# A planned kernel with its filler products taken out, but for one first group of seven

### What does this kernel compute?

```python
x = u                                              # (4, 512, 128)
x = x + 0.5 * (layernorm(x) @ sign(w).T)           # layer 0
x = x + ssm(layernorm(x))                          # layer 1: complex diagonal scan over 512 steps,
                                                   #   y = h @ C.T + xn @ D.T
x = x + 0.5 * (layernorm(x) @ sign(w).T)           # layer 2
x = x + 0.5 * moe(layernorm(x))                    # layer 3: 8 experts, top 2, width 176, and a shared one
x = x + linear_attention(layernorm(x))             # layer 4: 16 heads of 8, elu + 1
x = x + 0.5 * moe(layernorm(x))                    # layer 5: the weights of layer 3 again
```

### What does the change do?

`FILL` becomes 0, so no gap gets a filler. `WARM` goes from six products at 1.3 us of the plan's clock to seven at 1.4, costed at 0.43 us each where it was 0.22. (A gap ahead of `WARM` got three more products before; that is gone also.) What the plan does with the real steps is written as before, but it no longer gives banks to fillers, and TensorE's first group takes longer in its clock.

```diff
-FILL = 0.55
+FILL = 0.0
...
-WARM = [(1.3, 6)]
+WARM = [(1.4, 7)]
 PRODUCT_US = 0.22
+FIRST_PRODUCT_US = 0.43
+FIRST = 6.6
...
-        todo[me], before[me], begin[me], rank[me] = ({TENSOR: Cost(products * PRODUCT_US)}, [("warm", i)], [("warm", i)]), [], start, -1e3
+        todo[me], before[me], begin[me], rank[me] = ({TENSOR: Cost(products * FIRST_PRODUCT_US)}, [("warm", i)], [("warm", i)]), [], start, -1e3
...
-            if spare:
-                j, products = spare[-1], int((at - engine_free[TENSOR]) * FILL / PRODUCT_US)
+            product = FIRST_PRODUCT_US if engine_free[TENSOR] < FIRST else PRODUCT_US
+            products = int((at - engine_free[TENSOR]) * FILL / product)
+            if spare and products > 1:
+                j = spare[-1]
                 order[TENSOR].append((None, "warm", (warmed, products)))
                 bank_of[None, ("warm", warmed)] = (j, turns[j])
                 turns[j] += 1
-                bank_free[j] = engine_free[TENSOR] + products * PRODUCT_US + 2.5 * HOP[TENSOR]
+                bank_free[j] = engine_free[TENSOR] + products * product + 2.5 * HOP[TENSOR]
```

### What did one profiled run look like?

How to read it: one execution, slowest core, us unless ns; L and a number is a source line. 1 busy time by engine, 2 the same in 40 slices (tenths; PEclk the granted TensorE clock), 3 DMA queues, 4 the chain that set the end, 5 groups by cost and what they waited for, 6 DMA issues and landing times.

```text
span 175.2 us, 4316 instructions
## 1 busy us (share of the span) xinstructions
PE 162.6 (93%) x1454; PEld 123.0 (70%) x1454; DVE 141.9 (81%) x534; ACT 115.5 (66%) x220; POOL 92.5 (53%) x165
## 2 busy tenths in 40 slices
PE   6996789788999979999999999999999999999992
PEld 2592436575577857877588889678877886878891
DVE  0599999999899999974799993599848996868770
ACT  3766140165695559899979696667796588489181
POOL 2063186977622635780770298637944764852600
PEclk9999889999999999999999999999999999999998
DMA  5970000000000000000000000000000010110011
GB/s 147 343 313 7 0 0 4 0 0 0 6 2 0 2 4 0 6 0 0 4 0 0 4 0 4 2 0 4 0 2 4 0 32 4 60 34 0 11 55 60
DMA packets 5317, 4.86 MB, mean 28 GB/s; under 512 B 432, under 2 KB 4784, under 8 KB 5296
## 3 DMA queue, kind: packets, MB, share of 16 engines
q1 hardware_dynamic: 5152, 4.37, 7.6%
q10 hardware_dynamic: 144, 0.22, 0.3%
HBM read 3.54 MB, written 1.05 MB: 26 GB/s over the span
## 4 chain that ended last, share of the span: by engine, by line
PE 66%; DVE 19%; POOL 7%; issue 5%; ACT 2%; DVEq 0%; POOLq 0%
PE bank L765 9%; PE bank L738 9%; PE bank L718 9%; PE bank L703 4%; PE bank L784 4%; PE bank L750 4%; PE bank L637 4%; DVE stats L1151 3%; PE bank L684 3%; PE bank L756 3%; PE bank L646 3%; PE bank L807 2%; DVE x L1172 2%; PE bank L707 2%; PE bank L822 2%
## 5 line engine op out<-in xcount | busy, mean ns | idle before, releaser
L1270 DVE SCALAR_TENSOR_TENSOR work<-bank,picked 128x512 bf16<-128x512 f32 (+1 forms) x72 | 42.2, 621 | 3.3 <-PE bank L718 3.0
L930 ACT ACTIVATE work<-bank 128x1024 bf16<-128x1024 bf16 x32 | 32.5, 1030 | 11.2 <-PE bank L738 11.2
L1031 POOL TENSOR_TENSOR work<-grown,picked 128x512 bf16<-128x512 f32 x24 | 24.5, 1040 | 19.3 <-ACT grown L923 10.7
L738 PE MATMUL bank<-ident_b,work 128*128 128x128 bf16 x352 | 26.4, 219 | 1.0 <-DVE work L1270 1.0
L1003 POOL TENSOR_SCALAR rstd<-moments 128x4 f32<-128x4 f32 x24 | 7.0, 292 | 37.3 <-DVE moments L1156 36.9
L738 PEld LDWEIGHTS bank<-ident_b,work 128*128 128x128 bf16 x352 | 21.6, 98 | 6.6 <-DVE work L1270 2.4
L718 PE MATMUL bank<-up_w,xl 128*128 128x512 bf16 (+1 forms) x96 | 26.1, 362 | 0.0
L1151 DVE BATCH_NORM_STATS2 stats<-x 128x6 f32<-128x128 f32 x96 | 21.9, 279 | 4.7 <-DMA x<-in_u 4.6
L892 ACT ACTIVATE xn<-x,rstd 128x128 f32<-128x128 f32 x34 | 14.4, 488 | 16.0 <-POOL rstd L1012 16.0
L765 PE MATMUL bank<-down_w,work 128*128 128x128 bf16 x352 | 24.2, 219 | 0.5 <-ACT work L930 0.5
L765 PEld LDWEIGHTS bank<-down_w,work 128*128 128x128 bf16 x352 | 21.6, 98 | 3.3 <-ACT work L930 0.7
(11 more groups left out here) (125 smaller groups left out, 321.4 us busy)
## 6 DMA issues: line engine op xcount, KB each, us to landing
x<-in_u SPq DMA_DIRECT2D x4, 256.0 KB, 4.9
out<-x SPq DMA_DIRECT2D x8, 128.0 KB, 1.8
pack_up<-in_up SPq DMA_DIRECT2D x1, 704.0 KB, 7.8
pack_down<-in_down SPq DMA_DIRECT2D x1, 704.0 KB, 9.1
pack_ssm<-in_ssm SPq DMA_DIRECT2D x1, 320.0 KB, 6.2
pack_attention<-in_attention SPq DMA_DIRECT2D x1, 256.0 KB, 9.2
pack_moe<-in_moe SPq DMA_DIRECT2D x1, 229.0 KB, 7.8
pack_first<-in_first ACTq DMA_DIRECT2D x1, 216.0 KB, 3.5
```

What stands on the lines that cost most here:

```text
L738: last = nc.tensor.transpose(y[:, P * k:P * (k + 1)], hid[b][:, t, P * u:P * (u + 1)], ident_b[:])
L930: ins = nc.scalar.activation(hidT[b][:, g, 0:E, :], y.rearrange("p (u c) -> p u c", u=E), ACT.Square)
L1031: nc.gpsimd.tensor_tensor(h, g, weights, ALU.mult).then_inc(done["weigh_grown"][POOL][b], 1)
L1270: release(nc.vector.scalar_tensor_tensor(out=h, in0=u, scalar=0.0, in1=weights, op0=ALU.max, op1=ALU.mult), b, "up", n, t, j)
```

### How fast was the old version?

| what | value |
|---|---|
| time, median of 3 | 178.68 us (176.96 to 178.68) |
| the profiled execution's own time | 177.01 us |
| its span | 175.2 us |
| PE busy | 162.6 us (93%), 1454 products |
| DVE busy | 141.9 us (81%) |
| ACT busy | 115.5 us (66%) |
| POOL busy | 92.5 us (53%) |
| filler products | 36: 30 on L646, 6 on L648 |

### What was expected?

VectorE, busy almost without a break to 35 us, would carry the lead: -1.5 + 1.0 + 0.9 = +0.4 us, less about 0.3 us slack, meant no change: 178.7 us, range 175.8 to 182.0.

### Did it help?

The kernel now needs 0.5% less time.

| what | before | after |
|---|---|---|
| time, median (lowest to highest), 4 executions each | 177.82 us (176.79 to 178.68) | 175.70 us (175.50 to 175.75) |
| time over the time before | | 0.995, 95% interval 0.9925 to 0.9974 |
| span of the profiled execution | 175.2 us | 173.8 us |
| filler products | 36 | 7 |

The changed kernel is faster by about half a per cent, clear of the noise; a second series gave 0.9899 (0.9833 to 0.9966).

A forecast was written before the change was run, and what follows sets the result against it.

The forecast's parts named there:

- the two charges: Set against the earlier start: 1.0 us for low clock in the state layer, 0.9 us for a later dip near 35.57 us.
- the start and the carrying of the lead: First turn on TensorE: 2.1 us sooner, less some 0.6 us at the slow rate; about 1.5 us carried on by VectorE.
- the first stretch of low clock: TensorE idle from about 13 to 17 us, state layer's turns and first products at half rate: 1 us of lead lost.
- the second stretch: Dip ahead of 35.57 us, filler near 31.5 us gone: about 1.7 us, chance one half, so 0.9 us.
- The credit for slack: Slack between the streams, claimed to hide about 0.3 us of the +0.4 us sum.
- The level: Whole kernel: the time before the change that the prediction counted from, 178.68 us; forecast 178.7 us.

### Why was the prediction wrong?

The prediction was 178.7 us, no change, within 175.8 to 182.0; measured were 175.70 us and a gain of half a per cent. Its view of the start was right; the two charges that it set against it were too high, and it stood on too high a level.

**The main cause.** The gain comes from TensorE reaching its first real work sooner. The kernel before had 13 filler products in front of the first turn, which could not start until 6.77 us though its data were in SBUF at 4.58; with seven it starts at 4.63. Putting five products back ahead of the turn, and nothing else, took the kernel from 175.46 to 176.94 us on one chip, as long as before the change (176.74 us there). With later fillers that held the granted clock full in both traces, twelve products against seven made 177.49 against 175.43 us (176.66 us without two executions at 178.54), and the two traces stay 1.86 to 1.91 us apart from the first turn to the end. Four of the ten executions with twelve took only 175.7 to 176.1 us and were not traced, so the full price is shown for the traced execution and the medians, not for every execution.

**Right: the start and the carrying of the lead.** The prediction had the turn 2.1 us sooner, 0.6 us of that lost to a turn at the slow rate, and 1.5 us left for VectorE, busy almost without a break behind it. Measured: 2.14 us, a turn of 1.09 us instead of 0.60, and 1.66 us at VectorE's first copy, still 1.64 us at 22 us.

**Mis-sized: the first stretch of low clock.** Without fillers TensorE was to idle from about 13 to 17 us, its clock to fall sooner, and the products that feed VectorE to run at half rate; this was charged 1.0 us. The stretch came as described, earlier and longer: half rate from about 16 to 23 us, where the kernel before had it from 20 to 23.6. In the trace it made VectorE wait 0.55 us once; the lead fell from 1.64 to 1.01 us and was back at 1.38 us at the next scan. In a second profiled execution the stretch was about half as long, and VectorE did not wait. With fillers over 0.8 of the later gaps the clock stayed full, the span was 173.4 us and not 173.8, and the median was the same, 175.46 us in both. So the term is 0.4 us at most. Most of the slow work lay beside VectorE's own: VectorE was still doubling its table, started the last doubling at 21.63 us, and took the first slow result at 22.23 us without a wait. The Trainium skill's page "TensorE: Matmul & The Clock Gate", section "Terms", puts the penalty of the time at low clock at about that time multiplied by (1 - K/N), K/N being the share of the clock granted; for the mean granted clock of 0.53 and 0.61 in the windows of 16 to 24 us, some 7 us at half, that gives an estimate of 3.4 us. The measured 0.4 us decides. Such a figure counts what TensorE can lose; here VectorE waited only 0.55 us for it.

**Wrong for this kernel: the second stretch.** With the four filler products near 31.5 us gone, a second drop was to fall on the state layer's products near 35 us, which are on the chain; it was given one chance in two and 1.7 us, 0.9 us in the sum. In the changed kernel's two profiled executions the granted clock is 1.00 from 24 to 160 us. The step was not invented, but about twice too dear: a drop did fall at that place in two kernels with a late start and no later fillers, the changed one with twelve products first (0.67 in 32 to 36 us) and the one before with its three later groups taken out (0.71). VectorE waited 0.84 and 0.81 us for it, and it made 0.8 us of the 1.8 us of span that the twelve products cost. With the early start and the three later groups put back, one execution had a drop at 25.9 us, and VectorE waited 1.09 and 0.78 us. In the traces the place of the drop varies with the start, the fillers and the execution, and its price with the place: at 16 to 23 us it was the cheapest of those seen. What sets the place stays open.

**The credit for slack** between the streams (0.3 us) was a guess without a row, but of the right size: after the first stretch the lead came back by 0.4 us. The kernel with seven products and later fillers, at full clock, shows it too: its first scan is 0.66 us ahead of the changed kernel's (25.02 against 25.68 us), its second only 0.29 us (29.85 against 30.14).

**The level.** The prediction counted from 178.68 us, the median of three of which one, and the profiled execution as well (177.01 us), stood 1.7 us lower. Of 64 further executions of the kernel before, 46 took 175.7 to 177.1 us, and the medians of the three series were 176.74, 176.74 and 176.99 us (176.60, 176.68 and 176.36 without those above 178.4). So, of the miss of 3.0 us (178.7 - 175.7), about 1.9 us are the level (178.68 - 176.74), and the rest, about 1.1 us, is the forecast of no change. The traces put that part at 1.3 us: 1.0 + 0.9 - 0.3 = 1.6 us were charged, and 0.3 us (1.66 - 1.38) is what the lead lost.

**The later products** neither cost nor gave in the medians: with the three later groups put back the changed kernel took 175.47 us, as it is 175.46 and 175.70 us; with those groups alone taken out the kernel before took 176.83 us, as it was 176.74 us. Without any filler the kernel took 175.82 us.

### What carries over to other kernels?

Filler work ahead of the first real work is free only while the data are on their way: compare the end of the last filler with the arrival of the first tile, with the fillers costed at the rate they have there (0.43 us here, not 0.22). A delay there can be paid in full, as in the traced pair here, if the next engine is busy almost without a break behind it. A stretch of low clock is priced by what the consumer waits for in it, not by TensorE's own loss, and when a few executions fall on two levels, count from the level of the one whose trace is read.

### What did the runs show of the hardware?

- At the start the granted clock reads 1.00 although products of 512 columns come 0.43 us apart, and 0.22 us later on. 0.43 us for 512 columns is the rate of the 1.2 GHz level, 0.22 that of 2.4 GHz. The Trainium skill's page "TensorE: Matmul & The Clock Gate", section "Back-to-back issue gap", gives N / 1.2 GHz and N / 2.4 GHz + 2.5 ns, 427 and 216 ns for 512 columns, and the trace agrees. So the row of the granted clock could not be read here for the first microseconds; the spacing of equal products could.
- The full rate was not reached at a fixed time: in one kernel with twelve products the last took 0.38 us and the turn behind it 0.60 us, at 6.32 us; in the other, alike to this point, 0.63 and 1.04 us, with the turn at 6.53 us. As fillers take twice as long before the rise (0.43 against 0.22 us), a group can hold up what follows for longer in one execution than in another. That this makes the late-starting kernels spread more is argued, not shown.
- In the kernel before, TensorE had been idle for 1.81 us and then 0.78 us ahead of the drop at 20 us, with work between (busy 1.41 of the 4 us from 16 to 20) and thirteen fillers before.
- Equal mean clock does not mean equal time: executions of the kernel before at a mean of 0.99 took 175.8 to 178.8 us. Where the 178.4 to 178.8 us of some of them arise was not traced, and stays open.
